# A residual, norm, turned copy and three depthwise-style convolutions merged into one stage

## The edit

`residual_norm` and `depth_conv` are replaced by one stage, `middle`. It holds one image at a time on chip as 32 channels x 4 lines modulo four: lines q, q+4, q+8 and so on lie on partitions 32q to 32q+31. It adds the residual, stores x2 as it lies, turns it by matmuls with columns of the identity, normalises both copies on ScalarE, lets GpSimd copy them shifted by one line, and convolves with four matmuls of 32 columns per tap. The turned copy and y1 are also stored as they lie on chip. The norm of the next image is prepared while the present one is convolved. The coefficients of the batch norm before it are computed inside the stage. The graph convolution takes the same layout, whole images, and unrolled loops. In the closing stage GpSimd copies ScalarE's normalised tile instead of computing it again, and x2 comes in one transfer per half. In the deformable stage two fills on TensorE change places. Weights are laid out to match.

```diff
+def rows(t, b, q):
+    return t[b].rearrange("c (j q) w -> q c j w", q=4)[q]
+def low_lines(p):
+    return slice(8 * p + (p > 0), 8 * p + 8 + (p < 3))
-def load_row_pairs(sp, X, k, img, j, got, pad=0, rows=RC):
...
 def graph_conv(nc, sems, x1, gstat, wt, wts, y1, st):
...
+    L, NX, ND, NT = LINES, 3, 2, B * NCH
+        X = s.sb("x", [P, NX, L, W])
+        N, S = s.sb("n", [P, ND, L, W]), s.sb("s", [P, ND, L + 1, W])
+        O = s.sb("o", [P, 3, 1024])
...
+                def load(b):
+                    if b >= NX:
+                        sp.wait_ge(n_done, 4 * (b - NX + 1))
+                    for h in range(2):
+                        r = slice(L // 2 * h, L // 2 * (h + 1))
+                        for q in range(4):
+                            sp.dma_start(X[32 * q:32 * q + 32, b % NX, r], rows(x1, b, q)[:, r]).then_inc(x_in[b % NX][h], 16)
...
+                for b in range(B):
+                    if b + 2 < B:
+                        load(b + 2)
+                    for p in range(4):
+                        m = 4 * b + p
+                        sp.wait_ge(o_done, 2 * (m + 1))
+                        sp.dma_start(y1[b][:, 1024 * p:1024 * (p + 1)], O[:, m % 3]).then_inc(sent[m % 3], 16)
...
+                    for p in range(4):
+                        r = low_lines(p)
+                        g.wait_ge(n_done, 4 * b + min(p + 2, 4))
+                        g.tensor_copy(S[0:64, d, r], N[0:64, d, r]).then_inc(s_done, 1)
+                        g.tensor_copy(S[64:128, d, 8 * p + 1:8 * p + 9], N[64:128, d, 8 * p:8 * p + 8]).then_inc(s_done, 1)
...
+                for n in range(NT + 3):
+                    b, c = divmod(n, NCH)
+                    if b + 1 < B and c % 2 == 0:
+                        normalise(b + 1, c // 2)
...
+                for n in range(NT + 2):
+                    if n < NT:
+                        b, c = divmod(n, NCH)
+                        d = b % ND
+                        if c % 2 == 0:
+                            pe.wait_ge(n_done, 4 * b + c // 2 + 1)
+                            pe.wait_ge(s_done, 8 * b + 2 * (c // 2 + 1))
...
+                        for q in range(4):
+                            t, i = ((S, 4 * c), (N, 4 * c), (N, 4 * c), (S, 4 * c + 1))[q]
+                            mm = pe.matmul(ps_c[n % 2][32 * q:32 * q + 32, :], cw[:, q, :], t[:, d, i:i + 4, :], start=True, stop=True)
+                        mm.then_inc(conv, 1)
...
-def residual_norm(nc, sems, name, y, coef, x, x_out, pair, GS, turn=None):
...
-def depth_conv(nc, sems, x2, xt, GS, wt, hx, hy, up, stx, sty):
...
+def middle(nc, sems, y1, x1, st1, wt, pair, GS, x2, xt, hx, hy, up, stx, sty):
...
+        X, Y, XT = s.sb("x", [P, 2, L, W]), s.sb("y", [P, L, W]), s.sb("xt", [P, W // 4, H])
+        N, TN = s.sb("n", [P, L, W + 2]), s.sb("tn", [P, L, W + 2])
+        S, TS = s.sb("s", [P, L + 1, W + 2]), s.sb("ts", [P, L + 1, W + 2])
+        O = s.sb("o", [P, 3, 2, 1024])
...
+        FILLS, OUT = 32, 24
+        kinds = (("LX", "bx", hx), ("LP", "bp", up), ("LY", "by", hy))
...
+                def load(b):
+                    if b >= 1:
+                        sp.wait_ge(added, 4 * b)
+                    if b >= 2:
+                        sp.wait_ge(x_sent, 16 * (b - 1))
+                        sp.wait_ge(n_done, 4 * (b - 1))
+                        sp.wait_ge(fills, FILLS * (b - 2) + 8)
+                    for h in range(2):
+                        r = slice(L // 2 * W * h, L // 2 * W * (h + 1))
+                        sp.dma_start(Y[:].rearrange("p j w -> p (j w)")[:, r], y1[b][:, r]).then_inc(got[b % 2][h], 16)
+                        for q in range(4):
+                            sp.dma_start(X[32 * q:32 * q + 32, b % 2, L // 2 * h:L // 2 * (h + 1)],
+                                         rows(x1, b, q)[:, L // 2 * h:L // 2 * (h + 1)]).then_inc(got[b % 2][h], 16)
+                def store(b, m, p):
+                    sp.wait_ge(read_out, spot(b, m, 2 * p + 1)[1] + 1)
+                    sp.dma_start(kinds[m][2][b][:, 1024 * p:1024 * (p + 1)], O[:, m, p % 2]).then_inc(o_sent[m][p % 2], 16)
+                load(0)
+                for b in range(B):
+                    if b + 1 < B:
+                        load(b + 1)
+                    sp.wait_ge(added, 4 * (b + 1))
+                    sp.dma_start(x2[b], X[:, b % 2].rearrange("p j w -> p (j w)")).then_inc(x_sent, 16)
+                    sp.wait_ge(turned, 8 * (b + 1))
+                    sp.dma_start(xt[b], XT[:].rearrange("p j w -> p (j w)")).then_inc(t_sent, 16)
+                    for p in range(4):
+                        store(b, 0, p)
+                        store(b, 1, p)
+                    for p in range(4):
+                        store(b, 2, p)
...
+                for t in (N, S, TN, TS):
+                    g.memset(t[:], 0.0).then_inc(zeroed, 1)
+                g.wait_ge(zeroed, 4)
+                def shift(to, of, p, made, done, n):
+                    r = low_lines(p)
+                    g.wait_ge(made, n + min(p + 2, 4))
+                    g.tensor_copy(to[0:64, r], of[0:64, r]).then_inc(done, 1)
+                    g.tensor_copy(to[64:128, 8 * p + 1:8 * p + 9], of[64:128, 8 * p:8 * p + 8]).then_inc(done, 1)
+                for p in range(4):
+                    shift(S, N, p, n_done, s_done, 0)
+                for b in range(B):
+                    if b:
+                        g.wait_ge(fills, FILLS * b)
+                    for p in range(4):
+                        shift(TS, TN, p, tn_done, ts_done, 4 * b)
+                    if b + 1 < B:
+                        g.wait_ge(fills, FILLS * b + 24)
+                        for p in range(4):
+                            shift(S, N, p, n_done, s_done, 4 * (b + 1))
...
+                def normalise(b, p):
+                    if p == 0:
+                        a.wait_ge(steps, ST * (b + 1))
+                        if b:
+                            a.wait_ge(fills, FILLS * (b - 1) + 24)
+                            a.wait_ge(s_done, 8 * b)
+                    r = slice(8 * p, 8 * p + 8)
+                    a.activation(N[:, r, 1:W + 1], X[:, b % 2, r], ACT.Identity,
+                                 bias=nb[:, b:b + 1], scale=GS[:, 1, b:b + 1]).then_inc(n_done, 1)
...
+                def empty(b, m, c):
+                    fill, _ = spot(b, m, c)
+                    p, k = c // 2, c // 2 % 2
+                    uses = 2 * b + p // 2
+                    a.wait_ge(fills, fill + 1)
...
+                root(0)
+                for p in range(4):
+                    normalise(0, p)
+                for b in range(B):
+                    for c in range(NCH):
+                        empty(b, 0, c)
+                        empty(b, 1, c)
+                        if 2 <= c < 6:
+                            normalise_turned(b, c - 2)
+                        if c >= 4 and b + 1 < B:
+                            rectify(b + 1, c - 4)
+                    for c in range(NCH):
+                        empty(b, 2, c)
+                        if c == 2 and b + 1 < B:
+                            root(b + 1)
+                        if 3 <= c < 7 and b + 1 < B:
+                            normalise(b + 1, c - 3)
+                coefficients_vector(v, sems, co, ps_s, sems.ready)
...
+                def prepare(b, p):
+                    r = slice(8 * p, 8 * p + 8)
+                    v.wait_ge(relu, 4 * b + p + 1)
+                    v.tensor_tensor(X[:, b % 2, r], X[:, b % 2, r], Y[:, r], ALU.add).then_inc(added, 1)
+                    v.wait_ge(added, 4 * b + p + 1)
+                    for c in (2 * p, 2 * p + 1):
+                        v.bn_stats(sta[:, c], X[:, b % 2, 4 * c:4 * c + 4].rearrange("p j w -> p (j w)")).then_inc(steps, 1)
...
+                def turn(b, f):
+                    v.wait_ge(fills, FILLS * b + f + 1)
+                    if b and f == 0:
+                        v.wait_ge(tn_done, 4 * b)
+                        v.wait_ge(t_sent, 16 * b)
+                    q, half = f // 2, 16 * (f % 2)
+                    to = XT[:].rearrange("p jt (j q) -> p q j jt", q=4)[:, q, half:half + 16]
+                    v.tensor_copy(to, ps[(FILLS * b + f) % NB][:].rearrange("p (j jt) -> p j jt", j=16)).then_inc(turned, 1)
...
+                for p in range(4):
+                    prepare(0, p)
+                settle(0)
+                for b in range(B):
+                    for f in range(8):
+                        turn(b, f)
+                    for c in range(NCH):
+                        count(b, 0, c)
+                        if c >= 4 and b + 1 < B:
+                            prepare(b + 1, c - 4)
+                    if b + 1 < B:
+                        settle(b + 1)
+                    for c in range(NCH):
+                        count(b, 2, c)
...
+                def free(fill):
+                    if fill >= NB:
+                        b, f = divmod(fill - NB, FILLS)
```

(192 more changed lines are left out.)

379 lines of the change are left out of this document (113 added, 266 removed).

## The computation

```python
x = x + L0(_gn(x), ...)                # spectral convolution
# L1: conv over three rows, relu, product with A along w, batch norm, relu
y = relu(conv(_gn(x), conv_w, rows=3) + conv_b)
y = einsum('bctn,nm->bctm', y, A)
x = x + relu(batchnorm(y))             # x1 -> x2
# L2: on g = _gn(x)
h_x = depthwise3x3(g)                  # statistics over all images follow
h_y = depthwise3x3(g)                  # the same, other weights
out_standard = conv3x3(g)              # 32 -> 32 channels
...                                    # offsets from h_x and h_y, sampling along x and y, 1x1, batch norm, relu
x = x + L2(...)
x = x + conv3x3(_gn(x))                # L3: closing stage
```

## The kernel as it stood

| what | value |
|---|---|
| time, median of three | 4411.4 us (4409.97 to 4411.55) |
| the profiled execution, its own time | 4415.0 us |
| its span | 4413.3 us |
| TensorE busy (PE) | 3621.8 us, 82% |
| VectorE busy (DVE) | 2693.9 us, 61% |
| ScalarE busy (ACT) | 2211.7 us, 50% |
| GpSimd busy (POOL) | 1745.2 us, 40% |
| moved by DMA | 556.21 MB, 126 GB/s over the span |

### One profiled run, no edit

One profiled execution on the slowest core, in us unless ns is written; L12 is line 12 of the kernel. 1 busy time (PEld: TensorE's weight loads), 2 busy tenths in 40 slices (PEclk: granted clock), 3 DMA queues, 4 the chain that ended last, 5 costly groups with the idle time before them and its releaser, 6 DMA issues. The chain is left out here.

```text
span 4413.3 us, 148826 instructions
## 1 busy us (share of the span) xinstructions
PE 3621.8 (82%) x61891; PEld 2235.6 (51%) x61891; DVE 2693.9 (61%) x4331; ACT 2211.7 (50%) x2862; POOL 1745.2 (40%) x1526
## 2 busy tenths in 40 slices
PE   6834468336999977369999999999999999999577
PEld 5733445233333322146666666666666666666222
DVE  5404636443333335457877878778787787877554
ACT  5600014232222234247777777777777777777422
POOL 0031200011000012145656556565565655655698
PEclk9956669657999988679999999999999999999799
DMA  3296658898787757422212122121221212211695
GB/s 98 58 185 164 179 147 252 265 341 206 209 230 216 212 189 256 140 60 70 61 53 73 51 71 62 51 75 50 71 61 51 76 52 71 59 51 52 148 203 121
DMA packets 713904, 556.21 MB, mean 126 GB/s; under 512 B 65721, under 2 KB 637241, under 8 KB 703837
## 3 DMA queue, kind: packets, MB, share of 16 engines
q1 hardware_dynamic: 621832, 426.28, 37.3%
q10 hardware_dynamic: 81536, 88.24, 6.1%
q0 software_dynamic: 9984, 33.56, 2.2%
HBM read 349.99 MB, written 197.92 MB: 124 GB/s over the span
## 5 line engine op out<-in xcount | busy, mean ns | idle before, releaser
L1615 POOL TENSOR_SCALAR df_t<-df_t 128x1024 f32<-128x1024 f32 x1024 | 1064.8, 1040 | 925.4 <-ACT df_t L1669 925.4
L1689 DVE TENSOR_SCALAR df_t<-df_d 128x1024 f32<-128x1024 f32 x1024 | 1248.1, 1219 | 258.6 <-PE df_d L1760 255.5
L1669 ACT ACTIVATE df_t<-df_a 128x1024 f32<-128x1024 f32 x1024 | 1048.0, 1023 | 684.7 <-PE df_a L1760 684.7
L1812 PE MATMUL df_o<-df_t,df_zs 128*32 128x128 f32 x36864 | 1220.5, 276 | 0.5 <-DVE df_u L1707 0.5
L1812 PEld LDWEIGHTS df_o<-df_t,df_zs 128*32 128x32 f32 x36864 | 945.2, 110 | 393.5 <-issue 355.5
L1793 PE MATMUL df_z<-df_wz,df_x 32*128 32x288 f32 x4096 | 774.7, 454 | 6.1 <-POOL df_x L1635 5.8
L1675 ACT ACTIVATE df_zs<-df_z 128x576 f32<-128x576 f32 x1024 | 661.2, 646 | 7.3 <-PE df_z L1793 7.3
L1760 PE MATMUL df_a<-df_ix,net_sel 7*128 7x512 bf16 (+1 forms) x2048 | 504.0, 383 | 0.6 <-DVE df_zt L1722 0.6
L1760 PE MATMUL df_d<-df_ix,net_sel 7*128 7x512 bf16 (+1 forms) x2048 | 491.0, 379 | 0.0
L1695 DVE TENSOR_SCALAR df_t<-df_s 128x512 f32<-128x512 f32 x512 | 354.2, 692 | 140.7 <-PE df_s L1760 140.7
L1793 PEld LDWEIGHTS df_z<-df_wz,df_x 32*128 32x128 f32 x4096 | 307.4, 183 | 87.8 <-ACT df_zs L1675 66.9
(11 more groups left out here) (239 smaller groups left out, 4516.9 us busy)
## 6 DMA issues: line engine op xcount, KB each, us to landing
gc_x<-x SPq DMA_DIRECT2D x240, 128.0 KB, 3.4
dc_x<-x SPq DMA_DIRECT2D x240, 128.0 KB, 3.2
dc_xt<-x_2t SPq DMA_DIRECT2D x240, 128.0 KB, 4.7
fw_x<-in_x SPq DMA_DIRECT2D x32, 512.0 KB, 6.7
iv_x<-in_x SPq DMA_DIRECT2D x64, 256.0 KB, 4.7
x<-iv_x POOLq DMA_DIRECT2D x64, 256.0 KB, 4.9
y<-gc_o ACTq DMA_DIRECT2D x64, 256.0 KB, 3.9
r_y<-y SPq DMA_DIRECT2D x8, 2048.0 KB, 13.3
```

Of the source, the lines that this page charges most:

```text
L1615: g.tensor_scalar(t, t, 1.0, 0.0, ALU.min, ALU.max).then_inc(clipped, 1)
L1669: act.activation(t, ps_a[:], ACT.Relu).then_inc(a_read, 1)
L1689: v.tensor_scalar(t, ps_d[:], 0.0, 1.0, ALU.max, ALU.min).then_inc(d_read, 1)
L1812: mm = pe.matmul(ps_o[32 * q:32 * q + 32, 0:P], Zs[:, n % 2, q, 32 * k:32 * k + 32], T[:, n % 2, slot(k), P * q:P * q + P], start=(start a ...
```

## Timing with the edit

Run time went down by 5.7%.

| | before | after |
|---|---|---|
| time, median | 4410.7 us (4409.0 to 4411.6) | 4158.2 us (4156.7 to 4160.1) |
| the profiled execution, its own time | 4415.0 us | 4156.7 us |
| its span | 4413.3 us | 4155.0 us |

The ratio is 0.9428, with a 95% interval of 0.9412 to 0.9445: 252 us less.

A forecast was written before the change was run, and what follows sets the result against it. The prediction took TensorE to bound the merged, graph convolution and deformable stages, and GpSimd to hold up the closing stage. Merged stage 120, closing stage 45 and graph convolution 15 us came off 4411, giving 4231 us, range 4150 to 4320.

The forecast's parts named there:

- The turned copy: Merged stage: its 64 extra fills on TensorE each cost a third of a three-tap bank, 0.92 us.
- graph convolution: Graph convolution: reading each line once and no longer draining per image saves 15 us, TensorE being busy 52.6 of 60 us.
- closing stage: Closing stage: GpSimd copies taking half of its 3786 ns arithmetic stop binding; 45 us saved of TensorE's 61.6 us idle.
- deformable stage: Deformable stage: swapping two fills, with TensorE nearly full, is worth nothing that can be counted.
- merged stage: Residual, norm and depthwise convolution: laying the first stage under the second gives 652 us, 120 less than some 772.
- 35 were forecast: Merged stage: the first image's load, residual, statistics and norm stay exposed, about 35 us.
- A bank of three taps: Merged stage: each of 192 convolution banks takes TensorE 2.75 us, chosen between 2.57 before and 2.83 in the closing stage.
- 30 us allowed for stalls: Merged stage: 30 us for stalls, as one queue carries each image's 8 MB ahead of the convolution's stores.
- 48 MB to be moved: Closing stage: 48 MB still to move there was the reason to count only 45 us saved.

## Afterwards

### Why the direction was right, and which terms of the size were not

The kernel went from 4411 to 4158 us, 252 us or 5.7% less. The forecast was 4231 us, 180 less; the time lies just above the lower end of its range (4150). In the profiled executions, 31 us more than forecast came from the deformable stage, 25 from the closing stage, 14 from the graph convolution, and 4 each from the merged stage and the offsets.

**The main cause** is that the residual, its statistics, the norm and the turned copy now lie under the convolutions. Before, they took a stage of 224.6 us in which TensorE was busy 61.8 us, and then came 560 us in which it was busy 511. Now one stage takes 660.7 us, TensorE is busy 621 us of it, and an image costs exactly what TensorE needs, 77.2 us. That is 124 us, half of the gain. With the next image prepared after the present one instead of during it, and nothing else changed, the stage took 211 us longer, 871.7 us, at the same busy time of TensorE. That is also 87 us longer than the two old stages together: the new form by itself costs time, TensorE being busy 621 us where it was 573 (turning the images alone takes 117 us of matmuls for 57), and the overlap more than pays for it. With x2 and the turned copy back in their old layout the stage kept its length (661.2 us), so cheaper transfers are not what did it.

**The merged stage** was forecast at 652 us, 120 less. That the measured 124 is so near is luck, as errors in both directions cancel. Cut at the last convolution, as the forecast cut it, the stage takes 646 us: 29 ahead of the first turning matmul (35 were forecast), 617 of TensorE's work without a gap (587) and no stalls (30). The errors:
- A bank of three taps was taken at 2.75 us, from the closing stage before, where a bank showed 2.83 us at a clock of 0.96. At full clock it takes 2.57 us, as the wider form did (two banks in succession start at 861.21 and 863.78 us). That was 192 x 0.18 = 35 us too much. The closing stage's figure came from an engine that was kept waiting.
- The turned copy was priced at a third of such a bank, 0.92 us for each of its 64 fills (a fill is the group of matmuls that write one PSUM bank). It took 117.0 / 64 = 1.83 us, 58 us more in all. The number of columns is that of a tap, but the moving operand takes every fourth f32 element. With neighbouring pixels read instead, so that the turned copy holds other pixels and all else is the same, a fill took 59.2 / 64 = 0.93 us and the kernel 57 us less. The Trainium skill, in "SBUF — State Buffer", section "Door 1: The DMA port swizzle", says that on-chip memory has lines of 16 bytes and that at least two accesses to the same line are needed for full bandwidth. Every fourth f32 element is one access for each such line, and the two times agree with it. The same note counts a stride of four f32 elements as free; here the measurement decides, as a record took 1079 ns at exactly four and 615 with neighbours.
- The matmuls for the means and variances, 6.5 us in all, were not counted.
- The 30 us allowed for stalls behind one crowded queue did not come: TensorE's gaps inside an image are zero. Which of the buffers absorbs the stores, the two output tiles of each kind or the seven PSUM banks, was not tried.

**The closing stage** was forecast to lose 45 us and lost 70. The mechanism was right: with GpSimd's arithmetic put back alone, the stage went from 226.5 to 294.6 us. The forecast of 45 was what TensorE's gaps gave back, and that part came. From the first convolution to the end, before and after (us, busy (x records) of PE, PEld, DVE, ACT, POOL, then clock, DMA share, GB/s):

```profile
4159.60:4413.30 253.70, 195.34 (x1564) 61.09 (x1564) 129.54 (x201) 63.47 (x61) 234.28 (x62) 0.92 0.79 164
3966.80:4155.00 188.20, 175.69 (x1564) 58.04 (x1564) 119.43 (x204) 65.45 (x63) 83.64 (x62) 0.98 0.70 202
```

The gaps fell from 58.4 to 12.5 us, by 46. The reason for holding back 17 of the 62 us of waiting, the 48 MB to be moved, was wrong: between 4000 and 4080 us the transfers ran at 283 and 296 GB/s and no engine waited for one; 10.5 us of TensorE's gaps are still behind GpSimd's copies. What the forecast left out is that TensorE's own work became shorter: its busy time fell by 20 us, from 195 to 176, as the granted clock rose from 0.92 to 0.98 and a record of the convolution fell from 646 to 600 ns. With GpSimd's arithmetic put back alone these went back to 0.93 and 637 ns. The last 5 us lie ahead of the first convolution. The levels are 1.2 and 2.4 GHz, and the mean says how long each was granted. The Trainium skill, in "TensorE: Matmul & The Clock Gate", section "What's actually happening", has the clock follow how busy the engine has recently been; the trace agrees.

**The deformable stage** is the step that failed. The forecast said that changing the order of two fills was worth nothing that could be counted, because TensorE was nearly full. It was worth 31 us, and with the old order put back alone the kernel was 30 us slower. In each of 512 steps TensorE makes one fill of two taps that ScalarE reads and one of a single tap that VectorE reads, and it makes z, a product that ScalarE copies out of PSUM. With the single tap first, ScalarE got its data later, copied z later, and TensorE's next z waited for that 292 times in 1900 us, where a step takes 4.3 us. A part of a step before, and the same part after (TensorE, start us, length us): the fill for ScalarE, z, the main matmul.

```profile
3001.47 0.39 PE L1760 MATMUL df_a<-df_ix,net_sel 7*128 7x512 bf16 x2
3001.76 0.51 PE L1793 MATMUL df_z<-df_wz,df_x 32*128 32x288 f32 x2
...
3002.44 1.08 PE L1812 MATMUL df_o<-df_t,df_zs 128*32 128x128 f32 x32
```

```profile
2845.97 0.39 PE L1781 MATMUL df_a<-df_ix,net_sel 7*128 7x512 bf16 x2
2846.04 0.75 PE L1814 MATMUL df_z<-df_wz,df_x 32*128 32x288 f32 x4
...
2846.82 1.08 PE L1833 MATMUL df_o<-df_t,df_zs 128*32 128x128 f32 x32
```

The first matmul of z starts 0.29 us behind the fill before and 0.07 us after; from the fill to the main matmul it is 0.97 and 0.85 us. TensorE counts as busy meanwhile, since the fill's record of 0.39 us covers the wait: busy 1876 us of 1900 before, so "nearly full" told nothing. The wait stands under the weight load of z, 56.8 us for ScalarE in those 1900 us before. It came back with the old order, 57.6 us in 1950, and the whole stage grew by 30 us, so the length of such waits is not the time that they cost.

**The graph convolution** was forecast to lose 15 us and lost 29.4. Before, TensorE waited ahead of each image's convolution, 36.8 us in eight waits of which the first took 17.6; after, it waits once, 26.9 us. So the seven waits between images, 19.2 us, are gone; against that, the first convolution starts 19.9 us into the stage, for 12.6. Its busy time fell from 174.6 to 161.2 us, at a granted clock of 0.93 for 0.88. About 6 us more came from the stretch between the last convolution and the next stage's first load (14.6 us before, 8.6 after), where the coefficients of the batch norm were; they are now computed inside the next stage. The forecast took the 52.6 us busy of 60 as near the limit; in the middle of the stage TensorE is now busy 60.0 of 60 us at a full clock, where it was at 0.91. This part was not tried by itself, so which of its edits does what is not shown. The 3.9 us of the offsets are within what the changed kernel and the five made from it, with the same code there, differ by (303.8 to 317.1 us).

### What to carry to other kernels

When a stage that leaves an engine idle precedes one that fills it, add up the busy time of the full engine in the merged form: inside the images the stage reached that sum here (617 us), and what stays open is the first image's preparation and the coefficients after the last (29 and 15 us). Take the merged form's own matmuls for that sum, not the old ones: here it rose from 573 to 621 us. Price a matmul by how its moving operand is read, not by its columns alone, and from a stretch in which the engine was never kept waiting. An engine that is busy 99% can still be waiting inside its records: look at what its weight loads wait for, since the order of two independent fills may decide when another engine gives a bank back.

### What the hardware showed that was not expected

- A matmul of 512 f32 columns whose moving operand has a stride of four elements took 1079 ns, and 615 ns with neighbouring elements in runs of 32.
- GpSimd took 3786 ns for a tensor_scalar with two per-partition operands over 64 x 1024 f32, and 1050 ns for a copy of 64 x 1040 f32 into the lower 64 partitions. The copies of the same shape into the upper 64 averaged 1633 ns in the closing stage, and 1056 or 1529 ns for the two tiles of the merged stage; why is open.
- Gaps cost twice: in the closing stage with GpSimd's arithmetic TensorE waited 64 us for GpSimd where it waited 10.5 with the copies, and its own records were also longer, 637 ns for 600, at a granted clock of 0.93 for 0.99.
